# A mixture-of-experts layer behind linear attention: a separate order for the last two batches, the gap's exponential on GpSimd, and twelve result buffers

### What does this kernel compute?

```python
# x: (8, 512, 128); HEADS 4, DIM_HEAD 32, E 8 experts, K 2, hidden H 256
x = _layernorm(x + attn(x))       # attn adds x itself: the residual is 2x + out
x = _layernorm(x + ffn(x))

# attn
qkv = einsum('bnc,ck->bnk', layernorm(x) * gamma, w_qkv); q, k, v = split(qkv)
k = softmax(k, axis=1)
context = einsum('bnhd,bnhe->bhde', k, v)
out = einsum('bhde,bnhd->bnhe', context, q * DIM_HEAD ** -0.5) @ w_out + b_out + x

# ffn
probs = softmax(einsum('td,ed->te', xf, w_router))
topw, topi = top_k(probs, 2); topw = topw / sum(topw)
shared = (silu(xf @ sg.T) * (xf @ su.T)) @ sd.T
routed = sum over the two chosen experts e of topw_e * ((silu(xf @ Wg[e].T) * (xf @ Wu[e].T)) @ Wd[e].T)
return routed + shared
```

### What was edited?

The last two batches get an order of their own on each engine.

- TensorE: both up projections of batches 6 and 7 stand before their ranks; the shared down projection of batch 6 moves from period 9 to period 8, behind the transposes of batch 7; six matmuls on the identity (keep_clock) go.
- ScalarE: both Silus of batch 6 stand ahead of the first norm of batch 7; of batch 7, Silu of half 1 stands ahead of xt_high(0). The exponential of the gap of these two batches is no longer made here.
- GpSimd: it raises e to the gap for batches 6 and 7 (gap_power), for 7 between the scatters of batch 6.
- VectorE: places_and_weights is split in four, and the order for batches 6 and 7 is written out. The fetch of the second table moves behind xt_low(1) in the routed stage.
- SyncE: the first group's pads are stored one period earlier.
- The result tiles ysb are twelve instead of eight; four of them lie in expT, which attention no longer needs.

```diff
--- before.py
+++ after.py
@@ -38,7 +38,7 @@
     RW = D + 2
     IDX, WGT = D, D + 1
     NOWHERE = K * T
-    XR, YR = 16, 8
+    XR, YR = 16, 12
     PACK = 8
 
     ctx = ExitStack()
@@ -75,6 +75,7 @@
         ctx_beta = sb("ctx_beta", [P, P])
         ctxo_beta = sb("ctxo_beta", [P, D])
         neg_half = sb("neg_half", [P, C])
+        euler = sb("euler", [P, C])
         iota_e = sb("iota_e", [P, E], U32)
         region = [sb(f"region{q}", [1, E]) for q in range(2)]
         region_p = [sb(f"region_p{q}", [P, E], BF16) for q in range(2)]
@@ -146,7 +147,8 @@
         silu_r = [sb(f"silu_r{i}", [P, H]) for i in range(2)]
         hid_r = [sb(f"hid_r{i}", [P, H]) for i in range(2)]
         hT = [sb(f"hT{i}", [P, H]) for i in range(3)]
-        ysb = [sb(f"ysb{i}", [P, D]) for i in range(YR)]
+
+        ysb = [sb(f"ysb{i}", [P, D]) for i in range(YR - C)] + [expT[:, c * D:(c + 1) * D] for c in range(C)]
 
 
         y_in = [rows[k][:, :, 0:D].rearrange("p (b c) d -> p b c d", b=B) for k in range(K)]
@@ -319,7 +321,7 @@
 
             for a in range(B - 1):
                 second_copy(a)
-                if a == GROUPS[0][-1] + 2:
+                if a == GROUPS[0][-1] + 1:
                     store_pads(0)
             rows_landed(0)
 
@@ -356,6 +358,7 @@
         def _(pool):
             pool.memset(ident[:, :], 0.0).then_inc(ident_zero, 1)
             pool.memset(neg_half[:, :], -0.5).then_inc(bases_made, 1)
+            pool.memset(euler[:, :], 2.718281828459045).then_inc(bases_made, 1)
             pool.memset(share[:, :], 2.0 / P).then_inc(bases_made, 1)
             pool.wait_ge(ident_zero, 1)
             pool.affine_select(out=ident[:, :], in_=ident[:, :], compare_op=ALU.not_equal, fill=1.0,
@@ -370,6 +373,12 @@
 
             def norm2(a):
                 inverse_root(rstd2[:, :], vareps2[:, :], ve2_done, a + 1, rstd2_done)
+
+
+            def gap_power(a):
+                pool.wait_ge(gap_done, a + 1)
+                pool.wait_ge(wgt_done, a - 1)
+                pool.tensor_tensor(gap_exp[a % 2][:, :], euler[:, :], gap[a % 2][:, :], ALU.pow).then_inc(gap_exp_done, 1)
 
             def scatter(a, c):
                 g = a * C + c
@@ -382,7 +391,7 @@
                     pool.indirect_dma_start(xs_dram[group_of(a)][:, :], bass.IndirectOffsetOnAxis(pos[a % 2][:, c, k:k + 1], 0),
                                             rows[k][:, g, :], None).then_inc(rows_stored[a % 2], 16)
 
-            pool.wait_ge(bases_made, 1)
+            pool.wait_ge(bases_made, 2)
             norm1(0)
             pool.memset(tri_f[:, :], 1.0).then_inc(tri_zero, 1)
             pool.wait_ge(tri_zero, 1)
@@ -421,11 +430,15 @@
                     norm1(6)
                 if i == 3:
                     norm1(7)
+                if i - 2 == B - 2:
+                    gap_power(i - 2)
 
                 if ok(i - 3):
                     scatter(i - 3, C - 1)
                 if ok(i - 2):
                     for c in range(C - 1):
+                        if i - 2 == B - 2 and c == C - 2:
+                            gap_power(i - 1)
                         scatter(i - 2, c)
 
             def norm3(b):
@@ -497,7 +510,7 @@
             act.activation(router[:, 0:E], router_raw, ACT.Copy).then_inc(router_hi_done, 1)
             for i in range(PERIODS):
                 if ok(i - 3):
-                    if i - 3 < B - 1:
+                    if i - 3 < B - 2:
                         silu(i - 3, 1)
                 if 1 <= i <= E:
                     split_weights(i - 2 if i > 1 else SH)
@@ -507,11 +520,14 @@
                     norm_out(i)
                     exps(i)
                     copy(prob[:, :], pA[:, :], expT_done, i + 1, prob_done)
+                if i - 2 == B - 2:
+                    silu(i - 2, 1)
+                    silu(i - 2, 0)
                 if i - 2 == B - 1:
+                    silu(i - 2, 1)
                     xt_high(0)
                     silu(i - 2, 0)
-                    silu(i - 2, 1)
-                if ok(i - 2):
+                if ok(i - 2) and i - 2 < B - 2:
                     gap_power(i - 2)
                 if ok(i - 1):
                     first_norm(i - 1)
@@ -519,7 +535,7 @@
                     copy(av[:, :], pA[:, 0:P], av_done, i + 1, av_copied)
                 if ok(i - 1):
                     x1_high(i - 1)
-                if ok(i - 2) and i - 2 < B - 1:
+                if ok(i - 2) and i - 2 < B - 2:
                     silu(i - 2, 0)
                 if ok(i):
                     copy(mix[:, :], pA[:, 3 * P:4 * P], mix_done, i + 1, mix_copied)
@@ -693,10 +709,11 @@
                 dve.wait_ge(gap_exp_done, a + 1)
                 dve.tensor_scalar(den[:, :], gap_exp[a % 2][:, :], 1.0, None, ALU.add).then_inc(den_done, 1)
 
-            def places_and_weights(a):
-                g = slice(a * C, (a + 1) * C)
+            def first_weights(a):
                 dve.wait_ge(den_done, a + 1)
-                dve.reciprocal(rows[0][:, g, WGT], den[:, :]).then_inc(w0_done, 1)
+                dve.reciprocal(rows[0][:, a * C:(a + 1) * C, WGT], den[:, :]).then_inc(w0_done, 1)
+
+            def spread_ranks(a):
                 dve.wait_ge(rank_done, a + 1)
                 if a == GROUPS[0][-1]:
                     read_counts(0)
@@ -709,8 +726,13 @@
                 rank = pR[:, 64:64 + C * E].rearrange("p (c e) -> p c e", c=C)
                 dve.tensor_tensor(slot_of[:, :, :, :], chosen[a % 2][:, :, :, :],
                                   rank[:, :, None, :].to_broadcast([P, C, K, E]), ALU.mult).then_inc(slot_of_done, 1)
+
+            def second_weights(a):
+                g = slice(a * C, (a + 1) * C)
                 dve.wait_ge(w0_done, a + 1)
                 dve.tensor_tensor(rows[1][:, g, WGT], gap_exp[a % 2][:, :], rows[0][:, g, WGT], ALU.mult).then_inc(wgt_done, 1)
+
+            def places(a):
                 dve.wait_ge(slot_of_done, a + 1)
                 if a >= 2:
                     dve.wait_ge(rows_stored[a % 2], 16 * K * C * (a // 2))
@@ -793,7 +815,7 @@
             dve.wait_ge(bias_hi_done, 1)
             dve.tensor_tensor(bias_parts[HP:, :, :], bout[HP:, None, :].to_broadcast([HP, C, D]),
                               bias_hi[HP:, None, :].to_broadcast([HP, C, D]).bitcast(F32), ALU.subtract).then_inc(bias_done, 1)
-            dve.wait_ge(bases_made, 2)
+            dve.wait_ge(bases_made, 3)
             dve.tensor_copy(share_r[:, :], share[:, :]).then_inc(bias_done, 1)
 
             def make_tri():
@@ -805,12 +827,11 @@
                 dve.wait_ge(ident_done, 1)
                 dve.tensor_tensor(tri_e[:, :], tri_e[:, :], ident[0:E, 0:E], ALU.add).then_inc(tri_cast, 1)
 
-            for i in range(PERIODS):
+            for i in range(B):
                 if ok(i - 1):
                     residual(i - 1)
                     first_stats(i - 1)
-                if ok(i):
-                    key_max(i)
+                key_max(i)
                 if ok(i - 1):
                     first_aggr(i - 1)
                     first_var(i - 1)
@@ -822,8 +843,7 @@
                     stats_x(3)
                 if ok(i - 2):
                     best_two(i - 2)
-                if ok(i):
-                    key_inverse(i)
+                key_inverse(i)
                 if ok(i - 2):
                     choose(i - 2)
                 if ok(i - 1):
@@ -832,52 +852,87 @@
                     members(i - 2)
                     sum_members(i - 2)
                     count_before(i - 2)
-                if i - 2 == B - 1:
-                    xt_low(0)
-                    base_sum(i - 3)
-                    for h in range(HH):
-                        product(i - 2, h)
-                if ok(i - 2):
                     denominators(i - 2)
-                if ok(i - 3) and i - 2 != B - 1:
+                if ok(i - 3):
                     base_sum(i - 3)
                 if ok(i - 2):
-                    places_and_weights(i - 2)
+                    first_weights(i - 2)
+                    spread_ranks(i - 2)
+                    second_weights(i - 2)
+                    places(i - 2)
                 if i - 2 == GROUPS[0][-1]:
                     count_tiles(0)
                 if i - 2 == GROUPS[0][-1] + 1:
                     mark_passed(0)
-                if i - 2 == GROUPS[0][-1] + 2:
-                    pack_experts(0)
-                if i - 2 == B - 1:
-                    count_tiles(1)
-                if 1 <= i <= E:
+                if i >= 1:
                     weights_low(i - 2 if i > 1 else SH)
-                if i == E:
-                    weights_low(E - 1)
                 if i == 1:
                     stats_x(5)
                     make_tri()
                 if i == 2:
                     stats_x(7)
-                if ok(i):
-                    mask_heads(i)
+                mask_heads(i)
                 if ok(i - 1):
                     x1_low(i - 1)
-                if ok(i):
```

(64 more changed lines are left out.)

### What does the profiler show before the change?

How to read it: one execution, slowest core, us unless ns; L and a number is a source line. 1 busy time by engine, 2 the same in 40 slices (tenths; PEclk the granted TensorE clock), 3 DMA queues, 4 the chain that set the end, 5 groups by cost and what they waited for, 6 DMA issues and landing times.

```text
span 263.6 us, 6148 instructions
## 1 busy us (share of the span) xinstructions
PE 223.9 (85%) x1490; PEld 193.3 (73%) x1490; DVE 188.5 (72%) x788; ACT 155.3 (59%) x363; POOL 168.7 (64%) x212
## 2 busy tenths in 40 slices
PE   7677879999999999898999999999999999990000
PEld 7455757897888887776999898999999999970000
DVE  3967689898889987776656656565656999970670
ACT  2235258778796875755666666666666667640950
POOL 3542227877878787876777766666765777668240
PEclk9999799999999999799999999999999999997555
DMA  6996102213121223374424332333326785110942
GB/s 188 330 392 142 40 0 93 73 52 92 41 92 52 82 92 113 90 189 103 118 81 108 100 96 83 94 80 89 89 52 187 209 231 139 51 36 7 296 137 80
DMA packets 42657, 30.41 MB, mean 115 GB/s; under 512 B 4824, under 2 KB 39262, under 8 KB 42624
## 3 DMA queue, kind: packets, MB, share of 16 engines
q1 hardware_dynamic: 36496, 20.77, 29.4%
q0 software_dynamic: 4544, 8.47, 9.8%
q10 hardware_dynamic: 1584, 0.79, 1.2%
HBM read 15.35 MB, written 13.47 MB: 109 GB/s over the span
## 4 chain that ended last, share of the span: by engine, by line
PE 48%; DVE 3%; DMA 2%; POOL 1%; issue 1%; ACT 1%; POOLq 0%; ACTq 0%; DVEq 0%
PE bank L1250 13%; PE bank L1155 7%; PE bank L1156 7%; PE bank L1157 7%; PE bank L1239 6%; PE bank L1134 3%; DMA rows<-ys_dram 2%; PE bank L1119 1%; PE bank L1125 1%; DMA ys_dram<-ysb,xin 1%; POOL ys_dram L437 1%; DVE stats L909 1%; ACT rows L476 1%; PE bank L1096 1%; DVE base L904 1%
## 5 line engine op out<-in xcount | busy, mean ns | idle before, releaser
L437 POOL DMA_INDIRECT ys_dram<-ysb,xin x78 | 76.7, 983 | 33.6 <-issue 27.8
L382 POOL DMA_INDIRECT xs_dram<-rows,pos x64 | 63.1, 987 | 22.3 <-issue 18.2
L886 DVE TENSOR_TENSOR hid_r<-bank,silu_r 128x256 f32<-128x256 f32 x78 | 32.9, 422 | 34.3 <-ACT silu_r L531 32.2
L1250 PEld LDWEIGHTS bank<-w_raw,hT 128*128 128x128 f32 x312 | 46.6, 190 | 7.1 <-issue 0.3
L1250 PE MATMUL bank<-w_raw,hT 128*128 x312 | 47.4, 274 | 0.0
L366 POOL TENSOR_TENSOR rstd<-vareps,neg_half 128x4 f32<-128x4 f32 x24 | 25.3, 1058 | 31.0 <-DVE vareps L583 14.8
L531 ACT ACTIVATE silu_r<-bank 128x256 f32<-128x256 f32 x78 | 29.9, 383 | 20.1 <-PE bank L1157 20.1
L1155 PE MATMUL bank<-w_hi,xt_hi 128*128 x78 | 37.5, 481 | 0.8 <-DVE xt_lo L776 0.8
L461 ACT ACTIVATE hT<-bank 128x256 f32<-128x256 f32 x78 | 30.0, 384 | 13.8 <-PE bank L1239 13.8
L1156 PE MATMUL bank<-w_hi,xt_lo 128*128 x78 | 31.0, 398 | 0.0
L1157 PE MATMUL bank<-w_lo,xt_hi 128*128 x78 | 30.7, 394 | 0.0
(11 more groups left out here) (157 smaller groups left out, 464.1 us busy)
## 6 DMA issues: line engine op xcount, KB each, us to landing
xin<-xs_dram SPq DMA_DIRECT2D x78, 65.0 KB, 2.4
w_raw<-experts_in SPq DMA_DIRECT2D x9, 384.0 KB, 7.1
rows<-ys_dram SPq DMA_DIRECT2D x13, 256.0 KB, 5.1
x_all<-x_in SPq DMA_DIRECT2D x8, 256.0 KB, 6.0
rows<-rows SPq DMA_DIRECT2D x8, 256.0 KB, 2.8
out<-x_all SPq DMA_DIRECT2D x7, 256.0 KB
ys_dram<-ysb,xin POOLq DMA_INDIRECT x78, 2.3
xs_dram<-pad_rows SPq DMA_DIRECT2D x16, 65.0 KB
```

Of the source, the lines that this page charges most:

```text
L382: pool.indirect_dma_start(xs_dram[group_of(a)][:, :], bass.IndirectOffsetOnAxis(pos[a % 2][:, c, k:k + 1], 0), rows[k][:, g, :], None).the ...
L437: pool.indirect_dma_start(ys_dram[:, :], bass.IndirectOffsetOnAxis(xin[j % XR][:, IDX:IDX + 1].bitcast(U32), 0), ysb[j % YR][:, :], None, ...
L886: dve.tensor_tensor(hid_r[j % 2][:, :], r_gu[j % 3][:, H:GU], silu_r[j % 2][:, :], ALU.mult).then_inc(rhid_done, 1)
L1250: last = pe.matmul(r_y[j % 2][:, 0:D], hT[j % 3][:, h * P:(h + 1) * P], wd, start=h == 0, stop=h == HH - 1)
```

### What were the times without the change?

| | |
|---|---|
| median of the timed runs | 265.33 us |
| the profiled execution, its own time | 265.33 us |
| its span in the profile | 263.6 us |
| TensorE busy | 223.9 us (85%) |
| VectorE busy | 188.5 us (72%) |
| ScalarE busy | 155.3 us (59%) |
| GpSimd busy | 168.7 us (64%) |
| TensorE's share of the chain that ended last | 48% of the span |

### What did the forecast say?

TensorE, never idle from about 126 to 235 us, was taken as the bound, so the routed stage's start counts. Terms 2.7 + 0.7 - 0.4 = 3.0 us gained gave 262.3 us, range 260.8 to 264.8.

### Faster or slower?

Faster: a run takes 1.0% less time than it did.

The kernel after the change takes 261.81 us (median of seven runs, 261.12 to 262.89); the kernel before takes 265.49 us in seven runs beside them (263.9 to 267.45). The ratio is 0.9896, with a 95% interval of 0.9864 to 0.9927: about 1% faster, 2.8 us by the ratio and 3.7 us between the two medians. The profiled execution took 262.89 us, the slowest of the seven, with a span of 261.1 us.

A forecast was written before the change was run, and what follows sets the result against it.

The forecast's parts named there:

- the routed stage keeps its length: Routed stage, about 126 to 235 us: TensorE is never idle there, so only the stage's start counts.
- the empty matmuls as 2.7 us of cost: Transition, after the ranks of batch 6: removing twelve matmuls that compute nothing was booked as 2.7 us gained.
- products at 106.1 us: Batch 6, both Silus ahead of the first norm: its products run from 106.1 to 107.4 instead of at 110.21.
- up to 0.5 us more: Transition: a shorter TensorE idle may keep the clock up, for up to 0.5 us beyond the 3.0 us sum.
- The shorter wait for the ranks, 0.7 us: TensorE before the ranks of batch 6: the second up projection covers 0.7 of the 1.24 us wait.
- The wait for the first routed rows, 0.4 us: Start of routed work: row loads leave earlier, the table comes about 0.8 us later, leaving some 0.4 us of wait.
- The wait before the third tile, "stays at 0.75": TensorE before the third routed tile: the wait of 0.75 us should stay about as it is.
- GpSimd's second power, "just in time" at 115.2 us: GpSimd, behind two scatters of batch 6: the second 1.04 us power gives its result at about 115.2, just in time.
- Twelve result buffers, as the lag of GpSimd's stores would no longer fit "into eight with room": Routed stage: GpSimd's stores lag about six tiles, which fits twelve buffers but no longer eight with room.
- GpSimd's slack of 5.5 us in the routed stage: GpSimd waited only 5.5 us for results there; a later start and earlier TensorE end leave 1.7 us of slack.
- The end, "perhaps 0.2 us": Before the last loads: more buffers cost perhaps 0.2 us of waits.
- The strongest way to end slower: Around tile 16: late result stores free input buffers too late, TensorE stalls, its clock falls; time 267.5 us.

### Why was the prediction right in its time and wrong in how the gain comes about?

**The main cause.** The change shortens TensorE's way from the last batches to the steady routed stage, measured from the first gate matmul of batch 6's shared expert to the third routed tile, from 22.17 to 19.11 us. It does so by the new order: the products of batch 6 come at 106.39 us instead of 110.21, and its shared down projection (1.98 us) does its work in a period that TensorE had spent on empty matmuls, matmuls on the identity whose results nobody reads, at half clock, waiting for that batch's Silu and products. The stretch from the ranks of batch 6 to the next gate matmul, where this stands, shrank from 5.75 to 3.93 us. That it is this move, and not another part of the order, is read from the two timelines; the parts of the order were not run apart.

The experiments divide the 3.06 us, each by one profiled execution. With the waits of TensorE filled by more empty matmuls, so that the clock stays at its upper level, and the exponentials on ScalarE in both, the old order takes 21.62 us and the new one 19.18 us: 2.44 us for the order. Keeping the clock up in the old order gave 0.55 us (22.17 to 21.62), and the 0.07 us that remain are for the power on GpSimd. The parts overlap, so the split depends on the way taken: with the power on GpSimd and the clock at 1.00 the old order took 20.89 us, which makes 0.55 us for the clock, 0.73 for the power and 1.78 for the order. The power and the order both keep the same table load away from the Silus of batch 6. So the order is worth 1.8 to 2.4 of the 3.06 us.

The timed runs go the same way. The new order with the exponentials on ScalarE has a ratio of 0.9923 (0.9889 to 0.9958) to the old kernel without filling and 0.9908 (0.9874 to 0.9942) with it, the full change 0.9896 (0.9864 to 0.9927); the filling and the power have 0.9972 (0.994 to 1.0003) and 1.0007 (0.9978 to 1.0035) in the old order. And at a like mean clock the gain is still there: at 0.954 to 0.957 six executions of the old kernel took 263.07 to 263.81 us and three of the new one 261.12 to 261.39, by estimate some 2.4 us less.

**The time.** 262.3 us was forecast, with a gain of 3.0 us; 261.81 us was measured, with a gain of 2.8 us by the ratio and 3.7 between the medians, and the transition shrank by 3.06 us. That the routed stage keeps its length held: 112.57 and 112.46 us.

**The step that failed: the empty matmuls as 2.7 us of cost.** The move was forecast as it came, products at 106.1 us against 106.39 measured, but it was priced by the duration of the twelve empty matmuls that went. With them alone taken out of the old kernel it took 265.44 us against 265.08, ratio 1.0028 (0.9996 to 1.006), and the transition of its profiled execution grew to 23.26 us: 0.84 us were gained up to the next gate matmul, and 1.93 lost behind it, as real work ran at half clock. Nor is 2.7 us their price. From their start to the next matmul it is 2.41 us, and 1.25 us in the old order with the clock up, where TensorE then waits 0.41 us for the Silu. So 1.16 us of this term were the clock, which the forecast named as another term. What the gain rests on is what took their place: a down projection of 1.98 us that no longer has to be done in the next period.

**The sum came out near in part by luck.** Followed along TensorE, the terms are 2.41 us for the place of the empty matmuls, 0.60 for the shorter wait for the ranks, 0.52 for batch 6's second up projection, which no longer runs at half clock, and 0.37 for a shorter wait before the third tile; against them stand 0.3 us of wait for the first routed rows and 0.62 us of two waits that were not foreseen. That is about 2.98 of the 3.06 us. The forecast had 2.7 + 0.7 - 0.4.

**The clock was named as "up to 0.5 us more".** Keeping it up was worth 0.55 us in the old order, near that size, but it did not come on top of the 2.7 us, as shown above. Its weight is also greater than that. In the new order with the exponentials on ScalarE, with a first norm 0.6 us later, the clock went in one execution from 1.00 to 0.50 for about 3 us, and the transition took 20.80 us instead of 19.11; with the waits filled it stayed at 1.00 and the transition took 19.18 us. The Trainium skill, "TensorE: Matmul & The Clock Gate", section "What's actually happening", describes a gate that has only two levels, 1.2 and 2.4 GHz, and depends on how busy the array has been; the trace agrees on the levels, with 0.50 and 1.00 in the finer windows, and the half-clock down projection took 3.57 us against 1.98. With its waits filled by empty matmuls TensorE kept its clock in either order; that the busy share alone decides is not shown, as the last section says.

**The shorter wait for the ranks, 0.7 us.** It went from 1.24 to 0.64 us: 0.60.

**The wait for the first routed rows, 0.4 us.** The last gate matmul of batch 7 starts at 110.98 us and its neighbours follow each other every 0.23 us; the transposes start at 111.53 instead of about 111.2: 0.3 us. The earlier pads let the first load start at 108.53 instead of 109.42 us.

**The wait before the third tile, "stays at 0.75".** It is 0.38 us, since the low part of the tile is now made ahead of the second table; the wait is now for that table. Two waits that were not foreseen took 0.62 us together: 0.35 us before the last shared down projection, for VectorE's base sum, and 0.27 us for the tile counts.

**GpSimd's second power, "just in time" at 115.2 us.** GpSimd raises e to the gap of the two logits for the last two batches, in place of an exponential on ScalarE. The second result came at 116.39 us, behind an indirect transfer that took 1.82 us instead of 0.96. VectorE waited 1.00 us for it, TensorE 0.27. By the timed runs the power alone does not make the kernel faster: in the old order its ratio is 1.0007 (0.9978 to 1.0035). The Trainium skill, "ScalarE: Activation LUTs", section "What ACT_TABLE_LOAD costs", gives about 1283 ns for a load and about 1380 ns of drain with it. The trace agrees on the load, 1.28 us; a drain beside it is not seen here, as with the exponentials on ScalarE the load at 105.16 us is followed by the exponential at 106.46. The measurement decides: a switch of tables cost 1.28 us.

**Twelve result buffers, as the lag of GpSimd's stores would no longer fit "into eight with room".** Right in kind, and small. With eight buffers the new order has one wait of 1.15 us on VectorE and is 0.55 us longer in the routed stage of its profile; its ratio, 0.9906 (0.987 to 0.9942), cannot be told from 0.9896. What failed is GpSimd's slack of 5.5 us in the routed stage, which was read from the one row in which it waits for results. In the kernel before GpSimd was also idle for 26.9 us in 64 times put down to issue. The sum, 32.4 us in 74 times, less the usual 0.30 us of one issue (22.2 us), leaves about 10 us, an estimate. In the trace after GpSimd, with two powers more and less time, still waited 0.79 us for a result of VectorE ahead of the store at 230.62 us, with four stores to go, and the last TensorE work (232.65 to 233.98 us) is followed at once by its store at 234.47: GpSimd did not hold up the end.

**The end, "perhaps 0.2 us".** Between the landing of the last result store and the last load lie 0.25 us before (241.96 to 242.21) and 0.37 us after (239.13 to 239.50): 0.12 us with four more result tiles to be waited for. With eight buffers in the new order it is 0.25 us again (239.17 to 239.42).

**The strongest way to end slower.** It had late result stores free the input buffers too late, TensorE stall around tile 16 and the clock fall, for 267.5 us. Nothing of it is in the trace: the clock is 1.00 from 119 to 235 us.

### To carry over

Filler that keeps an engine's clock up is not worth its duration when it is removed; look at what the engine waits for at that place, and gain by moving real work there. When two parts of a change remove the same wait, take them out by more than one way before giving each a number. Before booking the duration of a matmul, read the granted clock of its stretch: the same instruction may be half as long at the other level. And read a queue's slack from all its idle time less the fixed part of each issue, not from the one row that names the producer.

### What did the runs show of the hardware?

A TensorE wait of 1.24 us, with short and sparse matmuls behind it, came before a fall to half clock, although the engine had been fully busy for the five microseconds ahead of it. The same place with a wait of 1.21 us, again with five fully busy microseconds ahead, kept its clock at 1.00 in the profiled execution of the old order with the power on GpSimd. So the wait alone does not decide, and one execution does not tell what a kernel does in the others.

The clock is also lost at other places. In the first 40 us, where these kernels hardly differ, its mean was 1.00 in one profiled execution, 0.96 in five and 0.91 in two, and the transition then started at 99.61 us, at 100.58 to 101.10 and at 102.41 to 102.48. The kernel before ran between 263.49 us at a mean clock of 0.950 and 267.44 us at 0.936 in one set of runs, a spread wider than the change is worth, so that a change of 1% here is better read from one stretch of two traces, measured from a common instruction, than from a few times.
